# A decoder block on eight cores: prologue rearranged, the attention's attends in one row, queries earlier

## What was changed

Nine edits, in the order of the diff's subjects: (1) the mean square and its root are made for two tiles at a time, and VectorE scales three of the four tiles instead of two; (2) `aux_hi` and `aux_lo`, the parts of the weights for B and C, are made in two pieces; (3) ScalarE copies the constant rows of 10 of the 24 pairs into `sta`, where VectorE copied all; (4) GpSimd makes the edges ahead of the third weight remainder (`rest_wx(2)`); (5) VectorE waits for the edges only ahead of the fourth step of `taps(0)`; (6) TensorE's convolution product waits for three steps of the taps instead of four; (7) at the attention, ScalarE copies `queries(0)` ahead of `values(3)`, and `queries(1)` goes ahead of `q_product(3)` on TensorE and of `probs_by_key(0, 0)` on ScalarE; (8) the first maxima, `maxima(0, 0)`, are taken between the statistics and the aggregates of tiles 1 to 3; (9) the four `attend` follow each other, behind `attn_out`.

```diff
-BY_DVE = 2
+BY_DVE = 3
+EYE_BY_ACT = (14, 19, 24)
...
 # TensorE
-                    pe.wait_ge(s["tap"], TAPS * (k if k >= PRE else k - 1))
+                    pe.wait_ge(s["tap"], TAPS * (k if k >= PRE else k - 1) - 1)
...
                 if k == BATCH:
                     pe.wait_ge(s["sta_in2"], 16 * 4)
+                    pe.wait_ge(s["mask_act"], 2)
...
-            pe.wait_ge(s["aux_lo"], 2)
-            for b, lo in ((bank[3], 0), (bank[4], N)):
+            for i, (b, lo) in enumerate(((bank[3], 0), (bank[4], N))):
+                pe.wait_ge(s["aux_lo"], i + 2)
...
             probs_to_keys(0, 0)
+            queries(1)
             q_product(3)
-            queries(1)
             probs_to_keys(0, 1)
...
-                attend(n - 1, 0)
-                attend(n - 1, 1)
                 attn_out(n - 2)
-                attend(n - 1, 2)
-                attend(n - 1, 3)
+                for g in range(GROUPS4):
+                    attend(n - 1, g)
...
-            attend(n, 0)
-            attend(n, 1)
             attn_out(n - 1)
-            attend(n, 2)
-            attend(n, 3)
+            for g in range(GROUPS4):
+                attend(n, g)
...
 # ScalarE
+            def constant_rows(i):
+                ks = slice(EYE_BY_ACT[i], EYE_BY_ACT[i + 1])
+                act.activation(sta[0:R_CONST, ks], spread(raw_eye[:], 1, EYE_BY_ACT[i + 1] - EYE_BY_ACT[i]), ACT.Copy
+                               ).then_inc(s["mask_act"], 1)
...
-            act.activation(aux_hi[:, :, 0:2 * N], aux_raw[:, :, 0:2 * N], ACT.Copy).then_inc(s["aux_hi"], 1)
+            for lo in (0, N):
+                act.activation(aux_hi[:, :, lo:lo + N], aux_raw[:, :, lo:lo + N], ACT.Copy).then_inc(s["aux_hi"], 1)
...
+            act.wait_ge(s["eye_in"], 16)
+            constant_rows(0)
             for k in range(2, PRE):
                 conv(k)
                 round_wx(k + X_SPLIT - 1)
             round_zh(1)
+            constant_rows(1)
             for k in range(BATCH):
                 decay(k)
...
             values(2)
-            values(3)
             r1_rows(1)
             queries(0)
+            values(3)
             r1_rows(2)
             r1_rows(3)
             probs(0, 0)
             probs(0, 1)
+            queries(1)
             probs_by_key(0, 0)
-            queries(1)
...
 # VectorE
-            dve.wait_ge(s["squared"], TILES)
-            dve.tensor_scalar(rstd[:], ss[:], 1.0 / D, RMS_EPS, ALU.mult, ALU.add).then_inc(s["mean_sq"], 1)
-            dve.wait_ge(s["pow"], 1)
+            for h, done in enumerate(("mean_x", "mean_sq")):
+                ts = slice(2 * h, 2 * h + 2)
+                dve.wait_ge(s["squared"], 2 * h + 2)
+                dve.tensor_scalar(rstd[:, ts], ss[:, ts], 1.0 / D, RMS_EPS, ALU.mult, ALU.add).then_inc(s[done], 1)
             for t in range(BY_DVE):
+                if t == 0:
+                    dve.wait_ge(s["pow_x"], 1)
+                if t == 2:
+                    dve.wait_ge(s["pow"], 1)
                 dve.tensor_scalar(xs[:, t], xa[:, t], rstd[:, t:t + 1], None, ALU.mult).then_inc(s["xs"], 1)
...
-            dve.tensor_copy(sta[0:R_CONST], spread(raw_eye[:], 1, PAIRS)).then_inc(s["mask"], 1)
+            dve.tensor_copy(sta[0:R_CONST, 0:EYE_BY_ACT[0]], spread(raw_eye[:], 1, EYE_BY_ACT[0])).then_inc(s["mask"], 1)
...
                 dve.wait_ge(s["tap"], TAPS * k + TAPS - 1)
+                if k == 0:
+                    dve.wait_ge(s["edge"], 9)
                 first = a3[:, :, 0:TAPS - 1]
...
-            dve.wait_ge(s["edge"], 9)
             taps(0)
...
+            def maxima(n, g):
+                dve.wait_ge(s["p_s"], GROUPS4 * n + g + 1)
+                if n and g == BY_ACT:
+                    dve.wait_ge(s["ex"], GROUPS4 * (n - 1) + g + 1)
+                dve.tensor_reduce(mx[:, g], bank[g].rearrange("p (h k) -> p h k", k=S), AX.X, ALU.max, negate=True
+                                  ).then_inc(s["mx"], 1)
...
-            variance(r1[:, rest], st6[:, rest], mv[:, rest], rl[:, rest], TILES - 1, "ln", 2, "ln_var")
+            variance(r1[:, rest], st6[:, rest], mv[:, rest], rl[:, rest], TILES - 1, "ln", 2, "ln_var",
+                     between=lambda: maxima(0, 0))
...
 # GpSimd
+            pool.wait_ge(s["mean_x"], 1)
+            root(rstd[:, 0:2], 2, "pow_x")
             pool.wait_ge(s["mean_sq"], 1)
-            root(rstd[:], TILES, "pow")
-            for i, (c, into) in enumerate(((slice(2 * N, AUX), slice(C_DT, C_DT + DT_ROWS)), (slice(0, 2 * N), slice(0, 2 * N)))):
+            root(rstd[:, 2:TILES], 2, "pow")
+            for i, (c, into) in enumerate(((slice(2 * N, AUX), slice(C_DT, C_DT + DT_ROWS)), (slice(0, N), slice(0, N)),
+                                           (slice(N, 2 * N), slice(N, 2 * N)))):
...
             rest_wx(0)
             rest_wx(1)
-            rest_wx(2)
             pool.wait_ge(s["par_in"], 16)
...
             assert steps[0] == 9
+            rest_wx(2)
```

More of the change, by code:

```diff
@@ L118, in program @@
         names = (
-            "norm_in par_in x_in0 x_in1 x_in2 x_in3 id_in aux_in dtp_in eb_first mask_in eye_in ctx_in tab_in wx_in0 wx_in1 wx_in2 wx_in3 zr_in0 zr_in1 zr_in2 "
+            "norm_in par_in x_in0 x_in1 x_in2 x_in3 id_in aux_in mean_x pow_x mask_act dtp_in eb_first mask_in eye_in ctx_in tab_in wx_in0 wx_in1 wx_in2 wx_in3 zr_in0 zr_in1 zr_in2 "
             "wo_in0 wo_in1 wo_in2 wo_in3 rows_out ec_out sta_in sta_in2 mov_in0 mov_in1 eb_in0 eb_in1 xw_in fw_in "
@@ L1342, in residual, with variance @@
                                          ALU.mult, ALU.add).then_inc(s["r1"], 1)
-            def variance(src, stats, m, r, n, counter, first, done):
+            def variance(src, stats, m, r, n, counter, first, done, between=None):
                 steps[0] = first
@@ L1353, in variance @@
                     step(dve.bn_stats(stats[:, t], src[:, t]))
+                if between:
+                    between()
                 dve.wait_ge(s[counter], steps[0])
@@ L1393, in less_maxima @@
                 for g in range(GROUPS4):
[L1394 to L1398, removed]
+                    if n or g:
+                        maxima(n, g)
                     if g >= 1 and g - 1 != BY_ACT:
```

## What the kernel has to compute

```python
def mixer(x):                       # 24 pairs of heads in the kernel
    xn = x * rsqrt(mean(x * x, -1) + eps) * norm_w
    z, xc, B, C, dt = split(xn @ in_proj_w.T)
    xc = silu(conv_b + causal_conv(xc, conv_w, conv_state))     # 4 taps
    dt = softplus(dt + dt_bias); A = -exp(A_log)
    h = exp(A * dt_t) * h + B_t * x_t                           # over 64 steps
    y = sum(h * C_t) + D * x_t
    return x + (rms(y) * inner_norm_w * silu(z)) @ out_proj_w.T
x = layernorm(x + mixer(x))
q = rope(x @ Wq); k, v = split(ctx @ Wkv); k = rope(k)
x = layernorm(x + softmax(q @ k.T / sqrt(8)) @ v @ Wout + bout)
x = layernorm(x + down(silu(gate(x)) * up(x)))                  # hidden 704
```

## Baseline

| | before |
|---|---|
| time, median of 3 runs | 263.72 us (262.69 to 264.49) |
| the profiled execution | 263.41 us |
| its span, slowest core (core 2) | 261.5 us |
| spans of the eight cores | 259.4 to 261.5 us |
| granted TensorE clock, mean | 0.996 to 1.000 |
| PE busy | 247.2 us (94%) |
| DVE busy | 207.3 us (79%) |
| POOL busy | 178.2 us (68%) |
| ACT busy | 160.7 us (61%) |

### Profiler output for the unedited kernel

One profiled execution on the slowest core, in us unless ns is written; L12 is line 12 of the kernel. 1 busy time (PEld: TensorE's weight loads), 2 busy tenths in 40 slices (PEclk: granted clock), 3 DMA queues, 4 the chain that ended last, 5 costly groups with the idle time before them and its releaser, 6 DMA issues.

```text
span 261.5 us, 6203 instructions; the slowest of 8 cores (259.4 to 261.5 us)
## 1 busy us (share of the span) xinstructions
PE 247.2 (94%) x2305; PEld 203.1 (78%) x2305; DVE 207.3 (79%) x358; ACT 160.7 (61%) x320; POOL 178.2 (68%) x181
## 2 busy tenths in 40 slices
PE   8797898999999999999999999998998999999993
PEld 8585666788887888888888888776886788899992
DVE  0697988699979886898698988998379889556575
ACT  4665876855785489547955595345326878943440
POOL 3396994599999983999299949995865784301011
PEclk9999999999999999999999999999999999999999
DMA  6932796766745563444333321500000000000002
GB/s 139 272 121 69 131 172 151 171 187 180 189 131 146 145 186 113 128 97 137 91 110 113 99 89 53 133 20 3 0 4 0 3 3 3 4 0 3 1 3 80
DMA packets 19272, 24.03 MB, mean 92 GB/s; under 512 B 3954, under 2 KB 16214, under 8 KB 19242
## 3 DMA queue, kind: packets, MB, share of 16 engines
q1 hardware_dynamic: 18538, 22.94, 34.1%
q10 hardware_dynamic: 704, 0.69, 1.1%
HBM read 22.80 MB, written 0.82 MB: 90 GB/s over the span
## 4 chain that ended last, share of the span: by engine, by line
PE 76%; DVE 8%; ACT 6%; POOL 4%; issue 3%; DMA 3%; SPq 0%; POOLq 0%; ACTq 0%
PE psum L446 35%; PE psum L557 14%; PE psum L536 5%; PE psum L509 3%; PE psum L767 3%; PE psum L818 3%; DMA ident<-k_ident 3%; DVE acc L1255 3%; PE psum L803 2%; PE psum L790 2%; PE psum L836 2%; POOL wx L1528 2%; PE psum L492 1%; PE psum L704 1%; ACT e_sb L934 1%
## 5 line engine op out<-in xcount | busy, mean ns | idle before, releaser
L1255 DVE SCALAR_TENSOR_TENSOR acc<-psum,par,acc 128x504 f32<-128x504 f32 (+2 forms) x72 | 52.8, 733 | 8.9 <-ACT acc L941 5.3
L557 PE MATMUL psum<-wo_raw,yz 128*128 128x256 f32 x192 | 45.6, 380 | 0.0
L557 PEld LDWEIGHTS psum<-wo_raw,yz 128*128 128x128 f32 x192 | 35.8, 190 | 5.0
L446 PE MATMUL psum<-xh,zh 128*128 128x512 f32 x96 | 37.6, 432 | 1.6 <-DVE yz L1308 1.6
L446 PE MATMUL psum<-xh,wx 128*128 128x512 f32 x96 | 35.8, 414 | 1.5 <-DVE acc L1259 1.5
L1552 POOL TENSOR_TENSOR e_sb<-e_sb,gd 128x512 f32<-128x512 f32 x24 | 33.5, 1394 | 1.8
L1528 POOL TENSOR_TENSOR wx<-wx_raw,wx 128x256 fp32r<-128x256 f32 x24 | 20.1, 844 | 21.3 <-ACT wx L919 21.1
L1544 POOL TENSOR_TENSOR gd<-g_sb,dd 128x512 f32<-128x512 f32 x24 | 31.5, 1311 | 0.5
L1615 POOL TENSOR_TENSOR ssq<-ssq,sq 128x512 f32<-128x512 f32 x22 | 30.3, 1378 | 1.5 <-ACT sq L1020 1.5
L1524 POOL TENSOR_TENSOR rl<-rl,mhalf 128x1 f32<-128x1 f32 (+2 forms) x9 | 5.7, 628 | 37.7 <-DVE rl L1358 37.7
L1024 ACT ACTIVATE psum<-psum 128x512 f32<-128x512 f32 x24 | 14.0, 582 | 23.5 <-PE psum L446 23.5
(11 more groups left out here) (198 smaller groups left out, 610.3 us busy)
## 6 DMA issues: line engine op xcount, KB each, us to landing
eb<-ec_rows SPq DMA_DIRECT2D x22, 256.0 KB, 4.5
zr_raw<-zr SPq DMA_DIRECT2D x24, 192.0 KB, 3.8
wx_raw<-wx SPq DMA_DIRECT2D x24, 128.0 KB, 5.0
wo_raw<-wo SPq DMA_DIRECT2D x24, 128.0 KB, 2.4
raw<-f_w SPq DMA_DIRECT2D x4, 352.0 KB, 5.0
raw_d<-f_wd SPq DMA_DIRECT2D x3, 256.0 KB, 3.4
eb<-ec_rows SPq DMA_DIRECT2D x4, 128.0 KB, 5.0
out<-xo SPq DMA_DIRECT2D x4, 128.0 KB, 1.7
```

The costliest lines, as they stand in the source:

```text
L446: last = pe.matmul(into, lhs, rhs, start=i == 0, stop=i == len(parts) - 1)
L557: last = pe.matmul(b_o[t // 2][:, t % 2 * D:(t % 2 + 1) * D], yz[:, k % 2, t * P:(t + 1) * P], wo_raw[:, k % O_RAW], start=k == 0 and t % ...
L1255: dve.scalar_tensor_tensor(a3[:, :, j:S], x3[:, :, 0:S - j], par[:, k, TAPS - 1 - j:TAPS - j], a3[:, :, j:S], ALU.mult, ALU.add).then_inc( ...
```

## A guess before measuring

TensorE was taken to bound the pairs and the attention, with another engine limiting only at the pairs' two ends. Terms -1.5 + 0.6 - 0.3 = -1.2 us gave 262.5 us, range 260.6 to 264.2.

## Timing with the edit

Change in run time: -0.88%.

The changed kernel takes 261.48 us (median of 8 runs, 260.45 to 262.55), the kernel before 263.81 us (8 runs, 262.69 to 264.49). The ratio is 0.9912, with a 95% interval of 0.989 to 0.9933: 2.3 us or 0.9% faster. The spans of the eight cores are 257.1 to 260.1 us (before 259.4 to 261.5).

What follows compares the result with a forecast made beforehand.

Steps and rivals of the forecast that it cites:

- The halved root mean square gains nothing: Kernel start: first transposes wait until 8.56 us for the identity matrix, input tiles are scaled before that; gain nothing.
- The taps start near 18.7, 2.4 us earlier: Prologue, VectorE: third remainder behind the edges, later wait for edges and fewer constant rows start first taps near 18.7 us.
- The wait: Prologue: VectorE's 1.81 us wait for GpSimd's edges leaves the path to the taps, moving behind three of four taps.
- the shorter copy: Prologue: VectorE copies constant rows of 14 of 24 pairs, 0.90 us less, of which 0.6 reaches the scan.
- The third weight remainder's price: Prologue, GpSimd: moving it behind the edges saves 4.02/3 = 1.34 us, less about 0.3 for the later auxiliary remainder.
- I carry 1.5 us into the pairs: Prologue's end: TensorE, busy with key products until about 22.0, keeps about 1.7 us; ScalarE's copies leave 1.5 us gained.
- ScalarE's copies: Prologue: two new copies on ScalarE, estimated 0.5 us each, take back some of the gain ahead of the decays.
- The attention's start, +0.6: Attention: first maxima ahead of the aggregates and values(3) behind first queries cost; early queries give part back; net +0.6 us.
- The fourth values behind the first queries: Attention's start: values(3) behind the first queries delays the first scores by 0.2 us.
- the aggregates start: Attention: with first maxima ahead, not before 198.1, aggregates and the root behind them come about 1.6 us later.
- The attends in one row, -0.3: Attention: output product starts 1 us earlier but its waiting addition is off the path; fewer switches give 0.3 us.
- The strongest way to the other side: Decays wait for scan-dependent transfers, move only 0.6; ScalarE's copies eat that; late root costs attention 1.5 us: 264.6 us.

## Afterwards

### Why the prediction was right on the sum, and wrong in its terms

The forecast was 262.5 us (260.6 to 264.2), 1.2 us faster. Measured were 261.5 us, 2.3 us faster (ratio 0.9912, 0.989 to 0.9933): the right direction, inside the range, and a change that was forecast at half its size.

**The main cause.** The gain is made in the prologue. VectorE had waited 1.81 us for the carried-state edges that GpSimd makes, and TensorE 1.51 us for VectorE's taps. By the medians over eight cores the first output product of the pairs comes at 39.22 us instead of 41.55, 2.33 us earlier, and everything behind it takes as long as before: 66.46 us from the first query product to the end before, 66.48 after. With the attention put back in its old order the time stayed at 261.9 us (ratio 0.9898). Where it comes from is best counted from the start of VectorE's copy of the constant rows to the first output product: 28.87 us before, 26.86 after. The late waits for the edges alone bring it to 27.76, 1.1 of the 2.0 us. With the third weight remainder moved behind the edges as well it is 26.7 to 26.8 on five cores, but 27.4 to 27.7 on three, where a small instruction of VectorE, the fourth tap step, falls behind a long one of GpSimd. With all of the change but the constant rows on ScalarE it is 26.83 on the one core where that step goes free, and 27.5 to 27.7 on the seven where it is caught. In the kernel after it is held up for 1.00 us, on all eight. So the late waits are worth 1.1 us for certain, and the other 0.9 is as much as this one step costs or spares: the remainder moved gives it where the step goes free, and where it is caught it takes the constant rows on ScalarE as well.

**"The halved root mean square gains nothing", as the transposes wait for the identity matrix: the reason was wrong.** It was read from one core. In the kernel before, 5 of 8 cores waited there for the scaled input. Core 0 of the kernel before:

```profile
7.61 1.06 PE L572 MATMUL psum<-ident,xs 128*128 128x128 f32 x8 [0.21 <-DVE xs L1189]
```

With the root put back whole, the transposes started at 8.02 instead of 7.50 us; over four kernels with the whole root they start at 7.83 to 8.19, over four with the halved one at 7.50 to 7.77. Most of the miss was harmless, since behind them ScalarE then waits for the norm's weights: 0.25 us reached the first output product, no more than what VectorE's copy behind it varies between kernels with the same root (12.15 to 12.67).

**"The taps start near 18.7, 2.4 us earlier": they start at 17.7, 3.2 us earlier.** The wait (1.81 us forecast) was right: with the waits moved alone the taps come 1.89 us sooner behind VectorE's copy. So was the shorter copy in kind: 0.6 us forecast at the taps, 0.5 measured, with a copy of 1.49 us instead of 2.23, 0.74 less and not 0.90. Two terms were missing. VectorE's copy started 0.26 us earlier. And VectorE became faster by itself: its scan took 0.69 us instead of 1.11, because no remainder ran on GpSimd any more when it started. With the waits moved and the remainder left in place the scan took 1.11 us again, and the taps 0.41 us more. In the kernel after a part of this only moved: the addition two instructions ahead of the scan now meets the second remainder and takes 0.92 us on core 7, where it took 0.41. The third remainder's price was misread as well: 4.02/3 = 1.34 us is a mean, and on core 2 the three took 0.73, 2.58 and 0.79.

**"I carry 1.5 us into the pairs": 2.33 us.** This is the term that was mis-sized, 0.8 us of the 1.1 by which the sum was short. The forecast held the gain back at TensorE, busy with the key products until 22.0 us. But those products start 0.96 us earlier too (medians 19.95 and 18.99), and the convolution product behind them 2.92 us earlier (23.55 and 20.63). Of the 3.19 us at the taps 0.86 was lost elsewhere; that the forecast also lost 0.9 us there, to key products and ScalarE's copies, is luck. It went mostly to one small instruction, the fourth tap step, 24 elements wide. Core 2 of the kernel before:

```profile
23.46 0.18 DVE L1259 TENSOR_TENSOR acc<-acc,edges 128x24 f32<-128x24 f32 x1
```

On core 7 of the kernel after it takes 1.02 us, as it now starts at 20.32, behind GpSimd's remainder of C (20.01 to 21.29). In the kernel with only the edges and waits moved, where both cases occur, the cores on which it took 0.18 us needed 20.8 us from the taps to the first output product, those on which it took 1.31 needed 21.8.

**The attention's start, +0.6: right in kind, measured +0.82.** The fourth values behind the first queries were put at 0.2 and cost 0.42 (4.07 to 4.49 us from the first query product to the first scores). Timeline of the kernel after, core 7:

```profile
194.83 0.38 ACT L1097 ACTIVATE q_t<-psum 128x256 f32<-128x256 f32 x1
195.10 0.60 ACT L1036 ACTIVATE v_rest<-psum 128x512 f32<-128x512 f32 x1
...
195.96 1.46 PE L792 MATMUL psum<-kbd,q_t 32*64 32x256 f32 x32 [1.00 <-ACT v_rest L1036]
197.07 0.69 DVE L1400 TENSOR_REDUCE mx<-psum 128x8 f32<-128x512 f32 x1 [1.35 <-PE psum L792]
197.68 0.30 DVE L1372 BATCH_NORM_AGGREGATE mv<-st 128x2 f32<-128x6 f32 x3
```

The first scores need both the first queries and all the values, so the queries copied first only wait for the values. VectorE then idles 1.35 us for the first scores with the aggregates in its queue behind them; before it had made them in that time and idled 0.39. The other 0.40 us is lost up to the third tile's scores. With this order undone the third tile's scores came 0.9 us earlier and the stretch to the end took 65.67 us instead of 66.48. Behind these maxima the aggregates start 6.21 us after the first query product instead of 4.29, 1.9 us later; the forecast had 1.6. How the 0.40 splits between the maxima and the second queries was not tried.

**The attends in one row, -0.3: measured -0.80.** The mechanism was right, but 0.3 us is what one row gives, and there are three: 0.30 for the row between the scores of the third and fourth tile, 0.50 for the two behind. Chain of waits of the kernel before, core 2, third tile:

```profile
214.00 1.04 PE psum L818 x32
215.04 1.06 PE psum L836 x4
216.11 1.04 PE psum L818 x32
217.15 1.26 PE psum L790 x30
```

And of the kernel after, core 7:

```profile
213.38 0.86 PE psum L838 x4
214.24 1.98 PE psum L820 x64
216.22 1.43 PE psum L792 x30
```

The attends and the output product take 3.14 us before and 2.84 after. The output product in the midst of the attends was 0.20 us longer than ahead of them, and two halves are 0.10 longer than the whole. The Trainium skill, page "TensorEngine Tiling (Array Packing)", section "Key Properties", says that changing the tiling mode drains TensorE. The trace agrees in kind: attends use 128x64 tiles and the output product 128x128, and with one pair of changes less a row takes 0.3 us less. That the drain is where this time goes is not shown by itself.

**The strongest way to the other side did not come.** The decays were not held by the transfers that depend on the scan: the scan started 0.88 us earlier and the first product of the decays 2.44. ScalarE's two copies (0.73 us each) did not eat the gain: from the taps to the first output product it takes 21.49 us with them and 21.41 with the waits alone moved and without them, while the fourth step took 1.00 and 0.97. And the root that came later in the attention cost 0.82 us with the rest of that edit, not 1.5.

### What to carry to other kernels

A prologue on several engines is a chain of queues: look for the one small result that a long queue waits for at its head, make it earlier, and wait for it as late as its first real use. Read the releaser of such a wait on all cores before calling a step free, since transfers land at other times on each. Where two engines race for a start within 0.02 us, the cores of one run fall into two groups: compare the groups, as their common median describes neither. And an operation put earlier in a queue helps only if its consumer waits for nothing else: the first queries ahead of the last values, and the maxima ahead of the aggregates, put a wait where there had been work, and the best kernel measured by its stages was the one without them (65.67 us behind the pairs instead of 66.48).

### What the runs showed of the hardware

GpSimd holds up VectorE where VectorE's instruction has two inputs in SBUF. A 24-element addition of two SBUF tiles takes 0.18 us alone and 1.31 to 1.34 us when it loses the start against a 1.3 us instruction of GpSimd. It then ends just behind that one, on core 7 of the kernel after at 21.34 against 21.29. And a scan of 256 elements with two SBUF inputs takes 0.69 us alone and 1.11 beside a remainder. The three large tap steps, with one input in PSUM, keep their 0.72 to 0.74 us in all kernels, beside a 1.28 us instruction of GpSimd too (core 2 of the kernel before, from 21.15). VectorE's copies hold up GpSimd in turn. Of the three weight remainders on core 2 of the kernel before, the second falls on VectorE's copy of the constant rows (12.97 to 15.13):

```profile
13.48 2.58 POOL L1528 TENSOR_TENSOR wx<-wx_raw,wx 128x256 fp32r<-128x256 f32 x1
```

With the shorter copy it takes 1.58 us, and the first, which began ahead of the copy, 0.73. The copy itself waits for that first one: with the edges alone it takes 2.23 us on core 0, where it starts 0.62 us ahead of the remainder's end, and 1.90 on core 7, where it starts 0.28 ahead. So by an estimate from these rows about 1.6 us of it is copying, and only this part became shorter with fewer rows.

The Trainium skill, page "SBUF — State Buffer", section "Who interferes with whom", says that a VectorE instruction with two SBUF inputs contends with a GpSimd instruction that reads SBUF, that one with at most one SBUF input outside the two-port modes doesn't, and, of the two-port modes, that whoever issues first gets the shared pair for the whole instruction. The traces agree with the first by the fourth tap step (0.18 and 1.31 us) and with the second by the large tap steps (0.72 to 0.74). For the third, the two-input addition too goes free or waits to the end of GpSimd's instruction, with starts within 0.02 us of each other; which mode the copies ran in the traces don't say.
